# Products whose results nobody reads, put into TensorE's queue ahead of the loops and in the drain

## The chip, the cores and the metric

The kernel runs on one core of a Trainium2 chip. The metric is the device time of one execution in microseconds. The median of three runs before the change is 616.05 us (615.69 to 617.93).

## What is computed

A decoder layer over 32 batches of 100 tokens with 256 features, all in float32. Three parts follow each other, each with a residual and a layer norm:

```python
x = layernorm(x + attn(x))          # 16 heads of 16, keys and values through a latent of 64, decay by distance
x = layernorm(x + xattn(x, ctx))    # one head of 64 over 361 context rows, masked
x = layernorm(x + ffn(x))           # 16 experts, each token to its best one, at most 200 tokens each
# ffn, for the rows routed to expert e:
h = relu(buf[e] @ W1[e] + b1[e])    # 256 -> 1024
y = h @ W2[e] + b2[e]               # 1024 -> 256, then times the token's gate
```

## The kernel before

The batches are worked on in a software pipeline. A body takes two batches a turn, and `turns` (L304) runs it for u = 0 to 5 written out, then as a loop from u = 6 to 15, and then for u = 16 to 20 written out again as the drain. `b(-k)` in a body is batch 2u - k, `p(-k)` is pair u - k, and a step whose batch or pair doesn't exist does nothing. So at u = 19 a step with `b(-7)` works on batch 31, and the steps with `b(-6)` and later do nothing.

Each engine has its own copy of the body with its own steps, and semaphores tie them together. The order within an engine is the written one: a step that waits holds up all behind it. The steps of TensorE that matter here are `scores` (L570), `turn` (L585, transposes the exponents of four heads into psT[0] or psT[1]), `weigh` (L597), `turn_cross`, `weigh_cross` and `cross_out` (L668, L677, L686), `turn_x2` and `logits` (L693, L702) and `places` (L711). `places` counts with small products which slot in its expert's buffer each token of a pair takes. Helpers `ready` (L285) and `free` (L509) make a step wait for its inputs and for its PSUM bank. The bank tiles M0, M1, M2 are shared in turn by most steps; psT[1] is the fourth of the eight banks, and the experts use it again as psH[3].

Ahead of the loop TensorE does `latent`, `queries` and `keys` of the first pair. Keys and queries are split in two parts, written to DRAM (`write_keys`, L361; `send_queries`, L977) and loaded back in the layout that `scores` reads (`place_keys`, L377). The first `scores` waits for that.

Behind attention, VectorE works out the slots (`put_slots`, L1281), ScalarE writes the token's row into one of two row tiles (`put_row`, L969), and GpSimd sends the row to its slot in DRAM with an indirect DMA (`dispatch`, L1513, semaphores `o_row`). `put_row` waits for the dispatch of two batches before, `put_slots` for those of the pair before. When all 32 dispatches have landed, SyncE loads the rows of the first experts (`load_bx`, L425, issued from L468 on). The weights of the first two experts are loaded from u = 18 and 19 on.

Then `experts` (L294) runs over 16 experts. In `expert` (L800), TensorE does the first layer in 16 float32 products of 200 columns, transposes the rows of the next expert (`rows_in`, L789) and does the second layer of the expert before (`second_layer`, L818). The transposed rows are copied by ScalarE (L1048) behind its part of the evacuation of the first layer.

A float32 product appears in the profile as two passes, each with a weight load of its own.

Of the kernel before, what the change touches and what calls it, by code (L numbers as in the profile page):

```python
# [16 lines left out]
P = 128  # L17
B, S, D = 32, 100, 256
# [40 lines left out]
def decoder_kernel(nc, a, out):  # L59
    ctx = ExitStack()  # L60
    with ctx:  # L61
# [22 lines left out]
        wq = sb("wq", [P, DC, D])  # L84
# [421 lines left out]
        def _(pe):  # L506
# [14 lines left out]
            pe.wait_ge(d_wc, 1)  # L521
            pe.wait_ge(p_set, N_SET)

            def latent(p, pb, *users, ahead=False):
                if not p.live or p.first != ahead:
                    return
                ready(pe, (l_xT, p.n(16)))
                free(*users)
                for c in range(DC):
                    i = mm(pb[:, 0:2 * S], wc[:, c, :, :].rearrange("p t l -> p (t l)"), xT[:, c, :], start=c == 0, stop=c == DC - 1)  # L530
                i.then_inc(s_lat, 1)
# [14 lines left out]
            def keys(p, pb, *users, ahead=False):  # L546
                if not p.live or p.first != ahead:
                    return
                if p.first:
                    pe.wait_ge(d_wu, 5)  # L550
                ready(pe, (d_lat, p))
                free(*users)
                for o in range(DC):
                    for k in range(2):
                        i = mm(pb[:, o * 2 * S:(o + 1) * 2 * S], wukS[:, k, o * P:(o + 1) * P], latS[:, :],
                               start=k == 0, stop=k == 1)
                i.then_inc(s_k, 1)
# [27 lines left out]
            def turn(b, g):  # L585
                if not b.live:
                    return
                ready(pe, (e_exp, b, Q, g + 1))
                if g >= 2:
                    ready(pe, (e_PT, b, Q, g - 1))  # L590
                else:
                    ready(pe, (e_PT, b.back(1), Q, g + 3))
                for j in range(HQ):
                    i = pe.transpose(psT[g % 2][0:S, j * S:(j + 1) * S], pr[:, g * HQ + j, :], ident[0:S, 0:S])  # L594
                i.then_inc(s_PT, 1)
# [47 lines left out]
            def context_values(b, pb, *users):  # L643
                if not b.live:
                    return
                ready(pe, (e_kv, b))
                free(*users)
                for m, (m0, mn) in enumerate(MT):
                    i = pe.transpose(pb[0:mn, m * P:(m + 1) * P], kvT[:, m0:m0 + mn], ident)
                i.then_inc(s_vh, 1)  # L650
# [42 lines left out]
            def turn_x2(b, pb, *users):  # L693
                if not b.live:
                    return
                ready(pe, (e_x2, b))
                free(*users)
                for c in range(DC):
                    i = pe.transpose(pb[:, c * S:(c + 1) * S], x2[:, b.par, c * P:(c + 1) * P], ident[0:S, 0:S])
                i.then_inc(s_x2T, 1)  # L700

            def logits(b, pb, *users):  # L702
                if not b.live:
                    return
                ready(pe, (e_x2T, b))
                free(*users)
                for c in range(DC):
                    i = mm(pb[0:S, 0:E], x2T[:, c, :], wg[:, c, :], start=c == 0, stop=c == DC - 1)
                i.then_inc(s_lg, 1)
# [13 lines left out]
            latent(first, M1, ahead=True)  # L723
            queries(first, M0, ahead=True)
            keys(first, M2, ahead=True)
            for s_ in (d_kl, d_ql):
                pe.wait_ge(s_, 1)

            def body(u):
                b, p = functools.partial(Batch, u), functools.partial(Pair, u)  # L730
                context_values(b(-7), M0, (e_qh, b(-7)))
                turn(b(-5), 2)
                scores(b(-4), 0)
                scores(b(-4), 1)
                cross_scores(b(-7), M1, (d_lg, b(-10)), (e_x1T, b(-7)))
                context(b(-6), M0, (e_vh, b(-7)), (d_ql, p(-1)))
                cross_out(b(-8), M2, (d_z1, b(-6)), (e_o, b(-8)))
                latent(p(-1), M1, (d_B, b(-7)), (d_lat, p(-2)))
                turn(b(-5), 3)
                values(b(-3), M2, (d_z2, b(-8)), (d_z1, b(-6)), (e_v, b(-4)))  # L740
                context_values(b(-6), M0, (e_kv, b(-6)))
                scores(b(-4), 2)
                scores(b(-4), 3)
                turn(b(-4), 0)
                turn_x2(b(-9), M1, (d_lat, p(-1)), (d_B, b(-7)), (d_lg, b(-10)))
                keys(p(-1), M0, (e_vh, b(-6)), (d_ql, p(-1)))
                weigh(b(-5), 0)
                weigh(b(-5), 1)
                weigh(b(-5), 2)
                weigh(b(-5), 3)  # L750
                turn_x1(b(-6), M0, (d_kl, p(-1)), (e_vh, b(-6)))
                scores(b(-3), 0)
                turn_cross(b(-7), M1, (e_x2T, b(-9)), (d_lat, p(-1)))
                turn(b(-4), 1)
                logits(b(-9), M2, (e_v, b(-3)), (d_z2, b(-8)), (d_lg, b(-11)))
                cross_query(b(-6), M0, (e_x1T, b(-6)))
                scores(b(-3), 1)
                turn(b(-4), 2)
                weigh_cross(b(-7), M1, (e_BT, b(-7)))
                cross_scores(b(-6), M2, (d_lg, b(-9)), (e_v, b(-3)))  # L760
                out_proj(b(-5), M0, (e_qh, b(-6)))
                context(b(-5), M1, (e_o, b(-7)), (d_lat, p(-1)))
                turn(b(-4), 3)
                scores(b(-3), 2)
                cross_out(b(-7), M0, (d_z1, b(-5)), (e_vh, b(-7)))
                turn_cross(b(-6), M2, (d_B, b(-6)))
                places(p(-5), M1, (e_kv, b(-5)), (e_o, b(-7)), (e_x2T, b(-9)))
                scores(b(-3), 3)
                weigh(b(-4), 0)
                weigh(b(-4), 1)  # L770
                weigh(b(-4), 2)
                weigh(b(-4), 3)
                values(b(-2), M2, (e_BT, b(-6)), (e_v, b(-3)))
                queries(p(0), M0, (d_z2, b(-7)), (d_z1, b(-5)), (d_kl, p(-1)))
                turn(b(-3), 0)
                turn_x1(b(-5), M1, (d_pose, p(-5)), (e_kv, b(-5)))
                weigh_cross(b(-6), M2, (e_v, b(-2)), (e_BT, b(-6)))
                turn(b(-3), 1)
                turn_x2(b(-8), M1, (e_x1T, b(-5)), (d_pose, p(-5)))
                cross_query(b(-5), M0, (d_ql, p(0)), (d_z2, b(-7)))  # L780
                out_proj(b(-4), M2, (e_o, b(-6)), (e_v, b(-2)))
                logits(b(-8), M1, (e_x2T, b(-8)))

            turns(pe, body, 5)
# [4 lines left out]
            def rows_in(r, loaded):  # L789
# [5 lines left out]
                        ins = pe.transpose(psX[:, k * HALF:(k + 1) * HALF], bx[:, r, i, c * P:(c + 1) * P], ident[0:HALF, 0:HALF])  # L795
                ins.then_inc(s_bT, 1)

            rows_in(0, 16)

            def expert(v, r, old1, old2, last):  # L800
# [843 lines left out]
```

## Time and profile before

| | us |
|---|---|
| median of the runs | 616.05 |
| the profiled execution | 616.01 |
| its span, from the first to the last instruction | 614.2 |
| TensorE busy | 560.1 (91%) |
| VectorE busy | 457.8 (75%) |
| ScalarE busy | 378.0 (62%) |
| GpSimd busy | 328.4 (53%) |
| mean granted clock of TensorE | 0.953 |

The profile is of one execution. Times in it are microseconds from the start of the span. A granted clock of 1.00 is 2.4 GHz, one of 0.50 is 1.2 GHz; a value between them is a mean over a stretch with both. PE is TensorE, DVE VectorE, ACT ScalarE, POOL GpSimd, and SPq, ACTq and POOLq are the queues of SyncE, ScalarE and GpSimd. A number in brackets at the end of a row of the timeline is the time that the engine was idle ahead of it, with what released it. Matmuls are pipelined, so that a product that stands alone shows a longer time than the distance from one to the next in a row of them.

### The profile page before, as it was taken

The numbers are of one execution on the slowest core, as the hardware profiler recorded it, in microseconds if no ns is written. First come the engines' busy times: TensorE is split into PE (matmuls) and PEld (weight loads), VectorE is DVE, ScalarE is ACT, GpSimd is POOL, SyncE is SP. The second block draws the span as 40 slices with busy tenths as digits, with TensorE's granted clock in tenths as the row PEclk, the third lists the DMA queues.
The fourth block names the chain that finished last, engine by engine and source line by source line (L and its number), as shares of the span: only waits on it lengthen the run. The fifth ranks groups of instructions, "written<-read, shape, count | busy, mean of one in ns | idle before, by whom it ended". The sixth has DMA issues, their size and how long they took to land. (4 is left out here: it accounts for less than half of the span.)

```text
span 614.2 us, 19913 instructions
## 1 busy us (share of the span) xinstructions
PE 560.1 (91%) x5736; PEld 506.0 (82%) x5736; DVE 457.8 (75%) x2111; ACT 378.0 (62%) x993; POOL 328.4 (53%) x560
## 2 busy tenths in 40 slices
PE   4589999999999999999999999519999999999992
PEld 3478888888888888888888787318999999999991
DVE  3267888988988988898898986414787687687782
ACT  1147778877887887887887887414635545545530
POOL 2134465766766765766676675430345535536534
PEclk9679999999999999999999999658999999999996
DMA  7865666656547547556555634522586877877820
GB/s 206 225 175 139 194 193 201 166 148 185 158 133 194 163 134 201 157 138 183 161 143 166 180 94 163 173 76 87 181 267 212 270 253 203 279 241 222 278 70 22
DMA packets 90392, 108.03 MB, mean 176 GB/s; under 512 B 14110, under 2 KB 78419, under 8 KB 90350
## 3 DMA queue, kind: packets, MB, share of 16 engines
q1 hardware_dynamic: 82832, 99.32, 55.2%
q0 software_dynamic: 4096, 5.81, 3.2%
q10 hardware_dynamic: 3422, 2.39, 1.5%
q8 instruction: 20, 0.33, 0.2%
q14 instruction: 22, 0.18, 0.1%
HBM read 81.97 MB, written 26.32 MB: 176 GB/s over the span
## 5 line engine op out<-in xcount | busy, mean ns | idle before, releaser
L1526 POOL TENSOR_TENSOR space<-space,mx 100x400 f32<-100x400 f32 x128 | 108.6, 855 | 86.3 <-DVE mx L1155 85.6
L1155 DVE CUSTOM_DVE_ANT_0 space<-bank,cst 100x100 f32<-100x100 f32 x512 | 102.2, 256 | 10.6 <-issue 5.6
L810 PE MATMUL bank<-bxT,w 128*128 128x200 f32 x512 | 92.0, 339 | 2.1 <-ACT bxT L845 2.1
L810 PEld LDWEIGHTS bank<-bxT,w 128*128 128x128 f32 x512 | 88.7, 194 | 2.6 <-ACT bxT L845 2.6
L832 PE MATMUL bank<-w2h,hh 128*100 128x256 f32 x256 | 72.8, 285 | 0.2 <-issue 0.2
L888 ACT ACTIVATE space<-space 100x400 f32<-100x400 f32 x128 | 68.6, 537 | 7.1 <-POOL space L1526 6.9
L832 PE MATMUL bank<-w2h,hl 128*100 128x256 f32 x256 | 71.8, 281 | 0.0
L832 PE MATMUL bank<-w2l,hh 128*100 128x256 f32 x256 | 71.8, 280 | 0.0
L845 ACT ACTIVATE pT<-bank 100x400 f32<-100x400 f32 x128 | 64.4, 504 | 6.0 <-PE bank L608 5.7
L594 PE MATMUL bank<-cst,space 100*100 100x100 f32 x512 | 65.7, 251 | 0.7 <-ACT space L888 0.7
L1509 POOL TENSOR_TENSOR rs<-ve,half 100x1 f32<-100x1 f32 x96 | 53.8, 561 | 11.6 <-ACT x L912 4.3
L1063 ACT ACTIVATE space<-bank,b 128x200 f32<-128x200 f32 x64 | 23.7, 422 | 57.5 <-PE bank L810 57.5
L594 PEld LDWEIGHTS bank<-cst,space 100*100 100x100 f32 x512 | 51.7, 129 | 7.2 <-issue 2.8
L1410 DVE TENSOR_TENSOR w2l<-w,w2h 128x2048 fp32r<-128x2048 f32 x16 | 36.7, 2292 | 24.7 <-ACT w2h L845 24.7
L582 PE MATMUL bank<-kM,qS 96*100 96x200 f32 x256 | 46.5, 285 | 7.7 <-DMA kM<-keys_d 6.2
L1595 POOL TENSOR_TENSOR vef<-mvf,epst 100x2 f32<-100x2 f32 x14 | 2.7, 196 | 93.8 <-DVE mvf L1439 93.8
L845 ACT ACTIVATE hh<-space 128x400 fp32r<-128x400 f32 x64 | 34.4, 538 | 29.4 <-DVE space L1399 28.3
L1163 DVE RECIPROCAL rec<-bank 128x200 f32<-128x200 f32 x32 | 44.9, 1404 | 3.5 <-PE bank L608 3.5
L608 PE MATMUL bank<-pT,vS 100*32 100x100 f32 x1024 | 45.9, 256 | 0.0
L1517 POOL DMA_INDIRECT slots<-row,slot x32 | 34.3, 1071 | 21.0 <-issue 21.0
L608 PE MATMUL bank<-pT,onesS 100*32 100x100 f32 x1024 | 45.2, 253 | 0.0
L1399 DVE TENSOR_SCALAR space<-bank,b 128x200 f32<-128x200 f32 x64 | 24.3, 421 | 26.9 <-PE bank L810 26.3
(148 smaller groups left out, 1496.4 us busy)
## 6 DMA issues: line engine op xcount, KB each, us to landing
w<-in_w SPq DMA_DIRECT2D x32, 1024.0 KB, 8.1
cT<-in_ctxT SPq DMA_DIRECT2D x32, 361.0 KB, 3.8
keys_d<-khl SPq DMA_DIRECT2D x64, 100.0 KB, 2.5
kM<-keys_d SPq DMA_DIRECT2D x64, 100.0 KB, 2.8
queries_d<-qhl SPq DMA_DIRECT2D x60, 100.0 KB
qS<-queries_d SPq DMA_DIRECT2D x30, 200.0 KB, 3.0
slots<-empty SPq DMA_DIRECT2D x5, 650.0 KB, 4.5
space<-slots SPq DMA_DIRECT2D x16, 203.1 KB
```

What stands on the lines that cost most here:

```text
L582: i = mm(psS[g % 2][0:S, k * 2 * S:(k + 1) * 2 * S], qS[:, b.par, at, c, :], kM[:, b.par, :, at, c, :], start=True, stop=True)
L594: i = pe.transpose(psT[g % 2][0:S, j * S:(j + 1) * S], pr[:, g * HQ + j, :], ident[0:S, 0:S])
L608: i = mm(psO[rows, cols], of, pT[:, g, j, :], start=g == k == 0, stop=g == Q - 1 and k == 1, tile_position=(0, j * STRIP))
L810: i = mm(psH[q][:, (j % 2) * CAP:(j % 2 + 1) * CAP], w1[:, r, c, j * P:(j + 1) * P], bxT[:, r, c, :], start=c == 0, stop=c == DC - 1)
L832: ins = mm(psL[i] if last else psY[k][0:HALF, i * D:(i + 1) * D], h_[:, k, j, rows], w_[:, k, j, :], start=j == 0 and first, stop=j == HC ...
L845: return act.activation(dst, src, ACT.Copy)
L888: act.activation(pr[:, g * HQ:(g + 1) * HQ, :], sc[:, g * HQ:(g + 1) * HQ, :], ACT.Exp).then_inc(e_exp, 1)
L1155: i = dve.tensor_tensor_reduce(sc[:, h, :], psS[g % 2][0:S, j * S:(j + 1) * S], dec, 1.0, -3.0e38, ALU.mult, ALU.max, mx[:, h:h + 1])
L1163: dve.reciprocal(rec[:, :], psO[:, DC * S:2 * DC * S]).then_inc(d_rec, 1)
L1410: dve.tensor_tensor(w2l[:, r, :, :], w2[:, r, :, :], w2h[:, r, :, :].bitcast(F32), ALU.subtract).then_inc(d_w2, 1)
L1509: pool.tensor_tensor(rs[:, 0:1], ve[:, :], half[0:S, 0:1], ALU.pow).then_inc(s_rs, 1)
L1526: pool.tensor_tensor(quad, quad, mx[:, g * HQ:(g + 1) * HQ].rearrange("p (h o) -> p h o", o=1).broadcast_to([S, HQ, S]), ALU.subtract).the ...
```

## The change

`keep_busy(n)` puts n float32 products in TensorE's queue. They multiply two parts of the weight tile `wq` and write to psT[1]; their results are overwritten later and never read. They wait for nothing and signal nothing. They are placed:

- 3 behind the keys of the first pair, ahead of the wait for the split keys and queries;
- 9 at the beginning of the body of u = 2, ahead of the first `scores`;
- in the drain at u = 19: 5 behind `weigh_cross` of batch 31, 1 ahead of `turn_x2` and 1 ahead of `logits` of batch 30;
- at u = 20: 1 ahead of `turn_x2` and 1 ahead of `logits` of batch 31, 2 ahead of the last `places`;
- behind the drain 10, then a wait of TensorE for all dispatches (`o_row`), then 6, then the first `rows_in`.

```diff
--- before.py
+++ after.py
@@ -521,6 +521,11 @@
             pe.wait_ge(d_wc, 1)
             pe.wait_ge(p_set, N_SET)
 
+            def keep_busy(n):
+
+                for _ in range(n):
+                    mm(psT[1][:, 0:D], wq[:, 0, 0:P], wq[:, 1, :], start=True, stop=True)
+
             def latent(p, pb, *users, ahead=False):
                 if not p.live or p.first != ahead:
                     return
@@ -723,11 +728,14 @@
             latent(first, M1, ahead=True)
             queries(first, M0, ahead=True)
             keys(first, M2, ahead=True)
+            keep_busy(3)
             for s_ in (d_kl, d_ql):
                 pe.wait_ge(s_, 1)
 
             def body(u):
                 b, p = functools.partial(Batch, u), functools.partial(Pair, u)
+                if isinstance(u, int) and u == 2:
+                    keep_busy(9)
                 context_values(b(-7), M0, (e_qh, b(-7)))
                 turn(b(-5), 2)
                 scores(b(-4), 0)
@@ -742,6 +750,8 @@
                 scores(b(-4), 2)
                 scores(b(-4), 3)
                 turn(b(-4), 0)
+                if isinstance(u, int) and u == B // 2 + 4:
+                    keep_busy(1)
                 turn_x2(b(-9), M1, (d_lat, p(-1)), (d_B, b(-7)), (d_lg, b(-10)))
                 keys(p(-1), M0, (e_vh, b(-6)), (d_ql, p(-1)))
                 weigh(b(-5), 0)
@@ -752,11 +762,15 @@
                 scores(b(-3), 0)
                 turn_cross(b(-7), M1, (e_x2T, b(-9)), (d_lat, p(-1)))
                 turn(b(-4), 1)
+                if isinstance(u, int) and u == B // 2 + 4:
+                    keep_busy(1)
                 logits(b(-9), M2, (e_v, b(-3)), (d_z2, b(-8)), (d_lg, b(-11)))
                 cross_query(b(-6), M0, (e_x1T, b(-6)))
                 scores(b(-3), 1)
                 turn(b(-4), 2)
                 weigh_cross(b(-7), M1, (e_BT, b(-7)))
+                if isinstance(u, int) and u == B // 2 + 3:
+                    keep_busy(5)
                 cross_scores(b(-6), M2, (d_lg, b(-9)), (e_v, b(-3)))
                 out_proj(b(-5), M0, (e_qh, b(-6)))
                 context(b(-5), M1, (e_o, b(-7)), (d_lat, p(-1)))
@@ -764,6 +778,8 @@
                 scores(b(-3), 2)
                 cross_out(b(-7), M0, (d_z1, b(-5)), (e_vh, b(-7)))
                 turn_cross(b(-6), M2, (d_B, b(-6)))
+                if isinstance(u, int) and u == B // 2 + 4:
+                    keep_busy(2)
                 places(p(-5), M1, (e_kv, b(-5)), (e_o, b(-7)), (e_x2T, b(-9)))
                 scores(b(-3), 3)
                 weigh(b(-4), 0)
@@ -776,9 +792,13 @@
                 turn_x1(b(-5), M1, (d_pose, p(-5)), (e_kv, b(-5)))
                 weigh_cross(b(-6), M2, (e_v, b(-2)), (e_BT, b(-6)))
                 turn(b(-3), 1)
+                if isinstance(u, int) and u == B // 2 + 3:
+                    keep_busy(1)
                 turn_x2(b(-8), M1, (e_x1T, b(-5)), (d_pose, p(-5)))
                 cross_query(b(-5), M0, (d_ql, p(0)), (d_z2, b(-7)))
                 out_proj(b(-4), M2, (e_o, b(-6)), (e_v, b(-2)))
+                if isinstance(u, int) and u == B // 2 + 3:
+                    keep_busy(1)
                 logits(b(-8), M1, (e_x2T, b(-8)))
 
             turns(pe, body, 5)
@@ -795,6 +815,10 @@
                         ins = pe.transpose(psX[:, k * HALF:(k + 1) * HALF], bx[:, r, i, c * P:(c + 1) * P], ident[0:HALF, 0:HALF])
                 ins.then_inc(s_bT, 1)
 
+            keep_busy(10)
+            for i in range(2):
+                pe.wait_ge(o_row[i], 16 * (B // 2))
+            keep_busy(6)
             rows_in(0, 16)
 
             def expert(v, r, old1, old2, last):
```

## Rows read from the trace of the kernel before

**Rows 1.** The page, the span in 40 slices: TensorE's busy tenths and granted clock.

```profile
PE   4589999999999999999999999519999999999992
...
PEclk9679999999999999999999999658999999999996
```

**Rows 2.** Busy time by windows: stretch, length, each engine's busy time, clock, DMA.

```profile
0.00:13.66 13.66, 5.46 (x18) 5.27 (x19) 4.62 (x11) 0.17 (x1) 3.52 (x18) 1.00 0.79 221
...
17.07:20.49 3.42, 2.75 (x8) 2.21 (x8) 0.00 (x0) 0.00 (x0) 0.00 (x0) 0.50 0.84 217
...
23.90:30.73 6.83, 4.68 (x22) 4.58 (x23) 3.67 (x27) 1.56 (x5) 1.72 (x3) 0.50 0.91 274
30.73:34.14 3.41, 1.57 (x14) 1.16 (x13) 3.09 (x25) 1.56 (x6) 1.95 (x3) 1.00 0.36 83
34.14:40.97 6.83, 6.50 (x79) 6.03 (x80) 3.55 (x22) 2.47 (x7) 3.00 (x4) 0.50 0.57 150
...
389.12:419.85 30.73, 12.84 (x51) 11.03 (x50) 6.17 (x37) 7.74 (x19) 9.93 (x19) 0.50 0.26 77
419.85:604.17 184.32, 180.47 (x1326) 179.43 (x1324) 139.15 (x276) 90.65 (x156) 85.11 (x90) 1.00 0.68 213
```

**Rows 3.** Timeline of TensorE, start of the kernel: start, time, operation, idle before.

```profile
11.66 2.50 PE L542 MATMUL bank<-xT,wq 128*128 128x200 f32 x8
...
16.39 0.45 PE L567 MATMUL bank<-wuvS,latS 128*100 128x256 f32 x2 [1.80 <-DVE khl L1137]
16.90 2.92 PE L542 MATMUL bank<-xT,wq 128*128 128x200 f32 x8
26.05 0.99 PE L582 MATMUL bank<-kM,qS 96*100 96x200 f32 x4 [6.24 <-DMA kM<-keys_d]
...
57.38 1.51 PE L542 MATMUL bank<-xT,wq 128*128 128x200 f32 x8
```

**Rows 4.** Timeline of TensorE, first experts.

```profile
413.09 0.90 PE L795 MATMUL bank<-cst,space 100*128 100x100 f32 x4 [10.03 <-DMA space<-slots]
414.59 8.25 PE L810 MATMUL bank<-bxT,w 128*128 128x200 f32 x32 [0.59 <-ACT bxT L845]
...
424.65 5.68 PE L810 MATMUL bank<-bxT,w 128*128 128x200 f32 x32 [1.47 <-ACT bxT L845]
```

**Rows 5.** Timeline of all engines, end of the batch loop.

```profile
393.62 1.18 PE L691 MATMUL bank<-xwo,oT 65*100 65x256 f32 x2 [3.85 <-ACT oT L845]
...
396.36 0.57 PE L699 MATMUL bank<-cst,x 100*128 100x100 f32 x2 [0.70 <-DVE pose L1251]
...
397.44 0.82 PE L708 MATMUL bank<-wg,x2T 128*100 128x16 f32 x4 [0.52 <-ACT x2T L845]
...
398.62 0.57 PE L699 MATMUL bank<-cst,x 100*128 100x100 f32 x2 [0.36 <-DVE lg L1209]
...
399.79 1.07 POOL L1517 DMA_INDIRECT slots<-row,slot  x1 [1.09 <-issue]
...
401.88 0.54 PE L717 MATMUL bank<-oh,cst 100*100 100x32 f32 x2 [1.43 <-DVE oh L1243]
...
403.19 0.18 DVE L1251 TENSOR_TENSOR pose<-bank,oh 100x32 f32<-100x32 f32 x1
```

**Rows 6.** The same timeline, the load of the first expert's rows.

```profile
409.66 0.31 SPq L426 DMA_DIRECT2D space<-slots  x1
```

**Rows 7.** Timeline of TensorE, shortly before 389.12.

```profile
385.47 0.60 PE L691 MATMUL bank<-xwo,oT 65*100 65x256 f32 x2
386.57 0.36 PE L699 MATMUL bank<-cst,x 100*128 100x100 f32 x2 [0.50 <-DVE mxB L1183]
...
387.99 0.45 PE L708 MATMUL bank<-wg,x2T 128*100 128x16 f32 x4
```

**Rows 8.** Busy time by windows, ahead of a rise and ahead of a fall.

```profile
16.39:20.49 4.10, 3.37 (x10) 2.60 (x10) 0.00 (x0) 0.00 (x0) 0.00 (x0) 0.58 0.79 201
...
386.10:389.12 3.02, 1.40 (x13) 1.20 (x14) 2.48 (x13) 1.39 (x5) 1.45 (x3) 1.00 1.05 378
```

## The prediction

> **What bounds the kernel now.** I read the span in 40 slices first [rows 1]. TensorE's row stands at 9 from slice 4 on, with one hole in slices 26 and 27, and its clock row falls from 9 to 6, 5 and 8 from that hole on. So TensorE bounds the two long stretches, and between them it neither works nor has its full clock. Then I cut the span where the granted clock changes [rows 2]. The low level (0.50, which is 1.2 GHz) holds in 17.07 to 20.49, 23.90 to 30.73, 34.14 to 40.97 and 389.12 to 419.85. The last is the pause between the batch loop and the experts: 30.73 us with 12.84 us of TensorE work. All work at the low level comes to 2.75 + 4.68 + 6.50 + 12.84 = 26.77 us; at 2.4 GHz it would be about half, so 13.4 us is the ceiling of what the clock can give. The 1.00 shown ahead of 13.66 is no level that the work shows: the eight passes of 11.66 took 2.50 us, and the same eight took 2.92 us at 16.90 (low) and 1.51 us at 57.38 (high) [rows 3].
>
> **Price of one added product.** It is float32, 128x128 against 128x256, two passes. The nearest rows are the 16 float32 products with 200 columns that took 5.68 us at the high clock [rows 4], 0.355 us each, and the four of 16.90 at the low one, 2.92 / 4 = 0.73 us [rows 3]. By 256/200 columns: 0.45 us high and 0.93 us low. There are 39 of them, 18 us at the high clock, all meant to lie in pauses. They write the second half-turn bank (psT[1]), which nothing holds at those places, so they add no semaphore wait of another engine; what they can delay is only what is queued behind them on TensorE. Only PE waits on the two o_row semaphores are new, and SP passes the same wait ahead of the load that the next product needs anyway.
>
> **Ahead of the loops: 3 and 9 products.** Three come after keys(first), at 14.6, in the idle 1.80 us that ends at 16.39 [rows 3]. High: 3 x 0.45 = 1.35 us, hidden. Low: 2.8 us, one too many, but the products behind it (values, queries of the second pair) end long before the pause of 6.24 us that the key loads end at 26.05 [rows 3]. So this costs nothing here, and it can keep the fall at 17.07 from coming: the four query products then take 1.5 instead of 2.9 us, and end near 18.4 rather than 19.8. Nine more from 18.4 last 9 x 0.45 = 4.0 us, to 22.4, and leave 3.6 us idle ahead of 26.05. Will the clock still be high then? After an idle 1.47 us it stayed high (424.65, [rows 4]); the idle stretch from 19.8 on was followed by a fall at 23.90 [rows 2]; 3.6 us lies nearer to the second. If it stays high until 26.05, work of 4.68 us up to 30.73 can halve, 2.3 us at most, and less arrives, since TensorE then waits for VectorE in 31 to 34 (1.57 us of work in 3.41 [rows 2]) and falls again. Bounds for this part: a gain of 2.3 us, a loss of (19.8 + 9 x 0.93) - 26.05 = 2.1 us, where all nine run low behind late queries. I take a gain of 0.3 us.
>
> **In the drain, the chain that sets its end.** From 393.62 the order is: cross_out of batch 31, residual, pose of pair 14, turn_x2(30), x2T, logits(30), lg, slots of pair 14, dispatch at 399.79, whose landing frees the row tiles for pair 15, whose dispatch ends at the slots load of 409.66, and that at 413.09 [rows 5, 6]. TensorE's pieces on it are 1.18, 0.57 and 0.82 us at the low clock [rows 5]; the same took 0.60, 0.36 and 0.45 us at the high one [rows 7]. At the high clock the chain is shorter by 0.58 + 0.21 + 0.37 = 1.16 us. The places of pair 15 (401.88) come earlier too and aren't the last to arrive.
>
> Does the clock rise in time? Five products go in behind weigh_cross(31), in the 3.85 us wait that ends at 393.62 [rows 5]. They start near 389.8, low, and 393.6 - 389.8 = 3.8 us is covered with work. The rises in the trace came after 3.37 us of work in 4.10 (20.49), 4.68 us (30.73) and 419.85 - 414.59 = 5.26 us [rows 2, 4, 8]; so a rise in or just after the pause is likely. If they all ran low they would end at 389.8 + 4.65 = 394.4, 0.8 us late; with a rise on the way they end before 393.6. The single ones (two ahead of turn_x2 and logits of batch 30, two of batch 31, then two together ahead of the last places) stand in the pauses ahead of 396.36, 397.44, 398.62, the logits behind it, and 401.88: 0.70, 0.52, 0.36, much the same again, and 1.43 us [rows 5]. At 0.45 us they are covered but for 0.1; at 0.93 they push the chain by 0.2 + 0.4 + 0.6 + 0.5 = 1.7 us. I take a gain of 1.0 us for this chain, bounds +1.16 and -1.7 - 0.8 = -2.5.
>
> Ten products follow the last pose (403.19 [rows 5] less 1.16, so about 402) and take 4.5 us high. Then PE waits for the last dispatch, which now comes near 408.5 (409.66 less 1.1). Six more take 2.7 us, to 411.2, and the slots land 413.09 - 409.66 = 3.4 us after their load is issued, near 411.9: covered at the high clock. If the idle 2 us ahead of the six brings a fall, as the one at 389.12 came after 1.40 us of work in 3.02 [rows 8], they run partly low, up to 5.6 us, and end between 411.2 and 414.1.
>
> **The first expert's first layer.** It took 8.25 us, of which 5.26 us at the low clock; the second one took 5.68 us [rows 4]. High from its first product it saves 8.25 - 5.68 = 2.6 us. What is late next is the evacuation: the second expert's products waited 1.47 us for ACT's bxT, which follows the last quarter of the first layer [rows 4]. That chain starts from TensorE's last quarter in either case, so it moves with it and the 2.6 us pass. Behind it the experts are TensorE work with hardly a pause (180.47 us busy in 184.32 [rows 2]), so a shift goes to the end whole. rows_in (0.90 us low) could give 0.4 us more; against that I set the six products that may be late, and count both as nothing. Bounds: +3.0, and -2.2 (six late to 414.1, no rise).
>
> **Sum.** 0.3 + 1.0 + 2.6 = 3.9 us. The profiled execution took 616.01 us (span 614.2 and 1.8 around it), which is the median of the runs, 616.05. Forecast: 616.0 - 3.9 = 612.1 us.
>
> The Trainium skill ("TensorE: Matmul & The Clock Gate", Part 1 on the HAM clock gate) advises for modelling that the ramp costs under 1% of a typical kernel's span. This trace does not agree: 13.4 us is 2.2% of 614.2. By that rule the whole gain would be at most an estimated 6.1 us, a time of 609.9.
>
> **Rivals.**
> 1. The first products hold the clock too: 26.05 to 30.73 runs high. For it: both pauses are filled but for 3.6 us. Against: that remainder, and the wait for VectorE that follows. 616.0 - 2.0 - 1.0 - 2.6 = 610.4 us, up to 0.8 us less with rows_in and the six on time. Chance 0.22.
> 2. The clock rises in the drain but is lost again in a pause behind the ten, and the first layer starts low. The rise then comes in it somewhat sooner than after 5.26 us. Gain 1.0 on the chain and up to 1 in the layer less the late six: 615 us. Chance 0.18.
> 3. Slower: the products run at the low clock and stand in the queue ahead of what the chain needs. Its place is the single ones and the six: 0.8 + 1.7 + 2.2 = 4.7 us late, plus up to 2.1 ahead of the loop; it decides where no rise comes before 396. Against: in each of the four stretches at the low level the clock rose while TensorE was working without a pause. 616.0 + 2.6 to 4.7, so 618.6 to 620.7 us. Chance 0.05.
> 4. It doesn't do what it says: TensorE gains in the drain, but the shift is taken up by something with its own pace, the weight loads or the dispatches. The loads for the first experts are issued before the pause; the dispatches follow the slots, which move. 616 us. Chance 0.05.
>
> **How the numbers follow.** Forecast case 0.50, with 611.4 to 613.4 of its own (rows_in and the six on time, or the chain at half its gain). With rival 1 at 0.22 and rival 2 at 0.18, the range of 8 in 10 reaches from 609.8 to 615.6. A measurement of this kernel can tell about 0.5%, 3.1 us, from no change: faster is below 612.9. Of the forecast case about 0.40 lies there, and rival 1 whole: 0.62. Within 0.5%: 0.10 of the forecast case, rival 2 and rival 4: 0.33. Slower: 0.05.
>
> **What would show it.** In the profile after: a granted clock of 1.00 from about 393 through the whole first layer of the first expert, that layer's 32 passes in about 5.7 us; cross_out at 0.6 us; the slots load about 1.1 us earlier. Ahead of the loop, the query passes of 16.90 in 1.5 us, and the first scores still at about 26.05, since the key loads set it. Wrong it would be if the clock between 400 and 420 shows 0.50 for more than 4 us, if a useful product waits behind added ones (cross_out later than 393.7), or if the experts' stage does not start earlier by what its first layer gained.

## The result, and the profile after

The changed kernel takes 614.61 us (median of 20 runs, 612.13 to 617.36), the kernel before 616.14 us beside it (20 runs). The ratio, estimated from all runs, is 0.9965, with a 95% interval of 0.995 to 0.998. It isn't the quotient of the two medians, which is 0.9975 and lies in the same interval. Every ratio below is estimated in the same way, against runs of the kernel before made beside it, and differs from the quotient of the medians by up to 0.0012. The gain is real, but at 0.25 to 0.35% it lies within the half per cent that counts as no change here. The forecast was 612.1 us; the range, 609.8 to 615.6, holds the time, and the case to which 0.62 was given, faster by over 0.5%, did not come.

The page of the profiled execution (614.04 us, span 612.2) answers rows 1. These are TensorE's busy tenths and its clock in 40 slices:

```profile
PE   4799999999999999999999999787999999999992
...
PEclk9969999999999999999999999889999999999997
```

The hole in slices 26 and 27 is filled and the clock there is 8 to 9 where it was 5 to 8. At the start one slice has gone from 6 to 9 and the next from 7 to 6.

The windows between the changes of the granted clock (stretch, length, busy time of each engine, clock, DMA share) answer rows 2:

```profile
14.00:27.66 13.66, 9.39 (x50) 7.87 (x49) 2.93 (x11) 2.18 (x5) 0.00 (x0) 1.00 0.73 192
27.66:41.31 13.65, 12.21 (x106) 10.45 (x105) 9.01 (x64) 5.59 (x14) 6.70 (x8) 0.50 0.61 159
...
389.47:392.88 3.41, 3.41 (x12) 2.96 (x13) 0.76 (x4) 0.00 (x0) 2.13 (x4) 0.50 0.68 216
392.88:403.12 10.24, 7.54 (x43) 4.92 (x41) 4.70 (x26) 4.12 (x11) 5.07 (x11) 1.00 0.13 37
403.12:406.54 3.42, 3.18 (x8) 2.58 (x9) 0.95 (x8) 1.83 (x5) 1.26 (x3) 0.50 0.17 46
```

In the drain the low level holds for 2 x 3.4 us instead of 30.7. At the start it now comes later, from 27.66, and stays longer: 12.21 us of work are done at it, against 4.68 + 6.50 = 11.2 us after 23.90 in rows 2.

The timeline of TensorE at the start, against rows 3 (L527 are the added products, L547 the queries, here of the second, third and fourth pair, L587 the first scores):

```profile
17.09 1.62 PE L547 MATMUL bank<-xT,wq 128*128 128x200 f32 x8
18.54 4.05 PE L527 MATMUL bank<-wq 128*128 128x256 f32 x18
26.34 0.62 PE L587 MATMUL bank<-kM,qS 96*100 96x200 f32 x4 [3.75 <-DMA kM<-keys_d]
...
39.51 2.41 PE L547 MATMUL bank<-xT,wq 128*128 128x200 f32 x8
...
57.65 1.51 PE L547 MATMUL bank<-xT,wq 128*128 128x200 f32 x8
```

The queries of the second pair took 1.62 us and not 2.92. This pair of profiles alone doesn't show that the three products did it, since the queries ran high in the second profile of the kernel before too (below). Over all fourteen profiles it does look so: in the eight with full-width products ahead of the queries these took 1.51 to 1.62 us every time, in the six others 1.52 to 2.92. The nine end at 22.6, and 3.75 us stay idle ahead of the first scores, which the key loads let start at 26.34, 0.3 us later than before.

All engines at the end of the batch loop, against rows 5 and 6:

```profile
394.92 0.68 PE L696 MATMUL bank<-xwo,oT 65*100 65x256 f32 x2 [0.97 <-ACT oT L869]
...
397.17 0.36 PE L704 MATMUL bank<-cst,x 100*128 100x100 f32 x2 [0.59 <-DVE pose L1275]
...
398.05 0.49 PE L713 MATMUL bank<-wg,x2T 128*100 128x16 f32 x4
...
400.26 1.07 POOL L1541 DMA_INDIRECT slots<-row,slot  x1 [0.76 <-issue]
...
410.13 0.31 SPq L426 DMA_DIRECT2D space<-slots  x1
```

The same operations of TensorE take 0.68, 0.36 and 0.49 us, where rows 5 have 1.18, 0.57 and 0.82. From cross_out of batch 31 (394.92) to the load of the slots (410.13) it is 15.21 us; it was 409.66 - 393.62 = 16.04. But cross_out itself starts 1.30 us later than before. It isn't held up by the products: TensorE was idle for 0.97 us ahead of it, waiting for ScalarE.

TensorE behind it, against rows 4:

```profile
410.20 2.83 PE L527 MATMUL bank<-wq 128*128 128x256 f32 x12 [0.72 <-DMA slots<-row,slot]
414.27 0.56 PE L815 MATMUL bank<-cst,space 100*128 100x100 f32 x4 [1.24 <-DMA space<-slots]
415.43 5.68 PE L834 MATMUL bank<-bxT,w 128*128 128x200 f32 x32 [0.59 <-ACT bxT L869]
...
422.92 5.68 PE L834 MATMUL bank<-bxT,w 128*128 128x200 f32 x32 [1.47 <-ACT bxT L869]
```

The first layer of the first expert takes 5.68 us and not 8.25, and the wait behind it is again 1.47 us. The second expert starts at 422.92 instead of 424.65, 1.73 us earlier. That is the sum of these parts: +1.30 (cross_out later), -0.83 (the chain), +0.71 (the slots land 414.27 - 410.13 = 4.14 us after their load, not 3.43), -0.34 (transposes at the high clock), -2.57 (the layer). So the two gains that were forecast are there, 3.7 us with the transposes, and 2.0 us were given back in places that the forecast had taken as fixed.

One part of the 1.30 us lies at the entry of the batch loop. ScalarE's copy of a row, at u = 6, waits for the landing of the first dispatch. In ScalarE's timeline of before and of after:

```profile
114.36 0.45 ACT L845 ACTIVATE row<-x 100x256 f32<-100x256 f32 x1
```
```profile
115.22 0.42 ACT L869 ACTIVATE row<-x 100x256 f32<-100x256 f32 x1 [0.43 <-DMA slots<-row,slot]
```

### The profile page after: what moved, and what is told of

Same layout as the page of the kernel before. It is cut to its first block and busy times, and to the rows that moved or that the text cites. A ratio compares the mean times of both kernels' runs of the same rounds, so it can differ in the third digit from the quotient of the medians.

```text
span 612.2 us, 20070 instructions
## 1 busy us (share of the span) xinstructions
PE 575.0 (94%) x5814; PEld 516.0 (84%) x5814; DVE 457.7 (75%) x2111; ACT 378.0 (62%) x993; POOL 328.1 (54%) x560
## 5 line engine op out<-in xcount | busy, mean ns | idle before, releaser
L834 PE MATMUL bank<-bxT,w 128*128 128x200 f32 x512 | 89.4, 333 | 2.1 <-ACT bxT L869 2.1
L834 PEld LDWEIGHTS bank<-bxT,w 128*128 128x128 f32 x512 | 86.1, 190 | 2.4 <-ACT bxT L869 2.4
L587 PE MATMUL bank<-kM,qS 96*100 96x200 f32 x256 | 47.0, 287 | 4.8 <-DMA kM<-keys_d 3.7
L645 PE MATMUL bank<-cT,xwkv 128*128 128x361 f32 x128 | 44.1, 467 | 0.0
```

Of the source, the lines that this page charges most:

```text
L587: i = mm(psS[g % 2][0:S, k * 2 * S:(k + 1) * 2 * S], qS[:, b.par, at, c, :], kM[:, b.par, :, at, c, :], start=True, stop=True)
L645: i = mm(pb[:, 0:M], xwkv[:, c, :], cT[:, b.par, c, :], start=c == 0, stop=c == DC - 1)
L834: i = mm(psH[q][:, (j % 2) * CAP:(j % 2 + 1) * CAP], w1[:, r, c, j * P:(j + 1) * P], bxT[:, r, c, :], start=c == 0, stop=c == DC - 1)
```

## The experiments

Theory 1: the clock gains what was forecast in the drain, nothing at the start, and what was given back are waits for DMAs that differ from one execution to the next. Theory 2: the added products themselves make the DMAs late. The first four kernels tell how much each half of the change does and how far executions of one kernel differ. Of each one the same three pieces were read from the timeline: from cross_out(31) to the slots load ("chain"), from there to the first transposes ("landing"), and from the first pass of the first layer to the next transposes ("layer"). For before they are 16.04, 3.43 and 422.67 - 414.59 = 8.08 us, for after 15.21, 4.14 and 5.52 us.

### The kernel before, once more

> The kernel before, profiled once more. Theory 1 (the state in which the clock meets the work differs from one execution to the next): the granted clock changes at other places than in the first profile, the first expert's first layer takes another time between 5.7 and 9 us, and the load of the slots lands after between 3 and 4.3 us in this kernel too. Theory 2 (the added products make the DMAs of the drain land later): here, without products, the slots load takes 3.4 us from its issue to the first transposes again, and the landing of the dispatch that holds ScalarE ahead of cross_out of batch 31 ends as in the first profile.

It took 615.46 us. Chain 16.02, landing 3.11, layer 7.62 us. So the layer's 8.08 us of the first profile was a slow one: where the clock rises within it differs. The landing did not rise above 3.4 without the products. And the start differs too. The queries of the second pair ran at the high clock here, with no product ahead of them:

```profile
17.66 1.52 PE L542 MATMUL bank<-xT,wq 128*128 128x200 f32 x8
```

### The changed kernel, once more

> The changed kernel, profiled once more and timed. Theory 1: the first layer takes 5.7 us or somewhat more, the chain from cross_out(31) to the slots load 15.2 us (16.0 in the kernel before), and the slots load lands after 3 to 4.3 us, not always 4.1. Ratio 0.996 to 0.998. Theory 2: it takes 4.1 us again, 0.7 us more than without the products.

614.54 us (10 runs), ratio 0.9967 (0.9949 to 0.9984). Chain 15.66, landing 4.61, layer 7.20 us. TensorE's timeline and a window of its clock:

```profile
416.01 0.57 PE L815 MATMUL bank<-cst,space 100*128 100x100 f32 x4 [1.71 <-DMA space<-slots]
417.17 7.36 PE L834 MATMUL bank<-bxT,w 128*128 128x200 f32 x32 [0.59 <-ACT bxT L869]
```
```profile
418.06:421.47 3.41, 3.41 (x12) 3.41 (x11) 0.00 (x0) 1.28 (x3) 0.00 (x0) 0.50 0.15 49
```

In this execution the clock fell at 418.06, inside the layer, after the wait of 1.71 us ahead of the transposes. That is close to the second rival of the forecast, seen in one of two executions; the rival had the layer start low, and here it started high and fell 0.9 us later. The late landing came again, and later still: 4.61 us. That speaks for theory 2, against the first. The chain missed its expectation of 15.2 us: the clock was low from 397.58 to 404.41, among the steps of the drain.

### Only the products ahead of the loops

```diff
-            keep_busy(10)
-            for i in range(2):
-                pe.wait_ge(o_row[i], 16 * (B // 2))
-            keep_busy(6)
...
-                    keep_busy(5)
```

All products of the drain are taken out.

> Only the 3 and 9 products ahead of the loop. Theory 1: the clock is high until about 28 us, and the batch loop still begins no earlier; TensorE is low from 28 to about 41 as before, so ratio 0.998 to 1.001 and no change in the drain. Rival: the first products gain what they were put there for, 1 us or more: ratio below 0.998.

618.13 us (12 runs), ratio 1.002 (1.0003 to 1.0036): slower than before, if by little, and just above the 0.998 to 1.001 that theory 1 expected. Chain 16.04, landing 3.12, layer 7.83 us. From the first scores to the queries of the third pair it takes 13.18 us, where the two profiles of before have 13.30 and 12.77. The first half of the change gains nothing. Its row of ScalarE at the entry of the loop waits longest of those shown:

```profile
116.01 0.42 ACT L869 ACTIVATE row<-x 100x256 f32<-100x256 f32 x1 [1.45 <-DMA slots<-row,slot]
```

### Only the products of the drain

```diff
-            keep_busy(3)
...
-                    keep_busy(9)
```

> Only the products of the drain, ahead of its steps and behind it. Theory 1: the whole gain of the change, ratio 0.994 to 0.998, with the first layer near 5.7 us and the chain from cross_out(31) to the slots load near 15.2 us. Rival (the start gives half or more): ratio above 0.998.

614.60 us (8 runs), ratio 0.9959 (0.9939 to 0.9979). Chain 15.13, landing 3.21, layer 5.52 us. The whole gain of the change is in the drain. The landing is short again, though the products of the drain are all there. So it isn't their work that makes it late.

### Where the late landing comes from

The DMA view of after, cut to the landing (410.13 to 414.27), lists a queue that the same view of before (409.66 to 413.09) doesn't have, q8, which carries instructions:

```profile
q1 hardware_dynamic: 609, 0.61, 47.6%
q8 instruction: 1, 0.02, 2.4%
```

One packet of 0.02 MB, just behind the load's issue. Each added product is four instructions, so the products move the point of TensorE's stream at which its next piece of code is fetched. Theory F: in the changed kernel that fetch falls into the load of the slots. (The profile names the queue only as one of instructions. That the packets are TensorE's code is read from the runs: the edits below change TensorE's stream alone, and the packet moves with them.) Two kernels move it without changing anything else, or change everything else and leave it. The first has products of 16 columns:

```diff
-                    mm(psT[1][:, 0:D], wq[:, 0, 0:P], wq[:, 1, :], start=True, stop=True)
+                    mm(psT[1][:, 0:16], wq[:, 0, 0:P], wq[:, 1, 0:16], start=True, stop=True)
```

> The changed kernel with each added product cut from 256 columns to 16: the same instructions at the same places of TensorE's stream, nearly no work. If the gain is the clock's, it goes: the first layer takes 7.5 us or more again, the chain from cross_out(31) to the slots load 16.0 us. Theory F (the added instructions move one fetch of TensorE's code into the load of the slots): the code transfer falls into the load here too, and the first transposes start 4.1 to 4.6 us after the load's issue; ratio 1.000 to 1.003, a little slower than before. Rival (the late landing is chance, or comes from the products' own reads): 3.1 to 3.4 us, ratio 1.000.

618.40 us (12 runs), ratio 1.0026 (1.0005 to 1.0048). Chain 16.02, layer 7.75, landing 3.77 us, with the code packet in it. The landing is later than in the kernel before, but less so than the 4.1 to 4.6 us that theory F expected:

```profile
412.41 2.72 PE L527 MATMUL bank<-wq 128*128 128x16 f32 x12 [1.34 <-DMA slots<-row,slot]
416.11 0.93 PE L815 MATMUL bank<-cst,space 100*128 100x100 f32 x4 [0.98 <-DMA space<-slots]
417.63 7.92 PE L834 MATMUL bank<-bxT,w 128*128 128x200 f32 x32 [0.59 <-ACT bxT L869]
```
```profile
q1 hardware_dynamic: 519, 0.52, 45.3%
q8 instruction: 1, 0.02, 2.4%
```

With the work taken out, the clock's gain is gone and the cost of the instructions stays. The second kernel writes most pairs of products as one of 512 columns (in all 16 products or 64 instructions fewer, 5 products of them ahead of the loop, 3 in the drain and 8 in the ten and the six; that count holds, where the expectation has another):

```diff
-            keep_busy(10)
+            keep_busy_wide(5)
...
-            keep_busy(6)
+            keep_busy_wide(3)
```

> The changed kernel with most pairs of products written as one product of 512 columns: the same time of work in 46 fewer products' worth of instructions at the point of the slots load. Clock as in the changed kernel (first layer 5.7 us). Theory F: the code transfer falls behind the slots load, near 416, the transposes start 3.1 to 3.4 us after the load's issue, and the time is 0.7 to 1 us below the changed kernel: ratio near 0.995. Rival: 4.1 to 4.6 us again, ratio as the changed kernel's, 0.9965.

613.45 us (12 runs), ratio 0.9959 (0.9943 to 0.9975). The changed kernel's two ratios, 0.9965 and 0.9967, lie inside this interval, so the whole time doesn't show whether the earlier landing is gained. The profile does show the landing itself. The fetch is at 416.75, behind the transposes. Chain 15.22, landing 2.95, layer 5.52 us:

```profile
410.78 2.81 PE L532 MATMUL bank<-wq 128*128 128x512 f32 x6 [2.33 <-DMA slots<-row,slot]
413.66 0.56 PE L823 MATMUL bank<-cst,space 100*128 100x100 f32 x4
```

One thing went the other way in wide. A fetch at 112.78 fell into the landing of the first dispatch at the entry of the batch loop, and ScalarE's wait there was the longest of all profiles, 1.87 us. That a fetch makes this wait longer isn't shown: in drain_only ScalarE waited 1.09 us with the fetch 3.6 us behind the dispatch's issue, in after only 0.43 us with the fetch 1.3 us behind it.

The last kernel of this row is narrow without its 12 products ahead of the loops:

```diff
-            keep_busy(3)
...
-                    keep_busy(9)
```

> The kernel narrow (products of 16 columns) without the 12 ahead of the loops: TensorE's stream is 48 instructions shorter ahead of the slots load, and nothing else of weight changes. Theory F: the code transfer falls behind the slots load, near 416 to 418, and the first transposes start 3.1 to 3.4 us after the load's issue (3.8 in narrow); chain from cross_out(31) to the slots load 16.0 us, first layer near 7.7 us, ratio 0.999 to 1.001. Rival (the added instructions as such make the landing late): 3.8 us or more, ratio 1.002 or above.

616.40 us (12 runs), ratio 0.9995 (0.9979 to 1.001). The fetch is just ahead of 418, the chain 16.02, the layer 7.52 us, and the landing 3.06:

```profile
415.84 0.93 PE L815 MATMUL bank<-cst,space 100*128 100x100 f32 x4 [0.27 <-DMA space<-slots]
417.36 7.69 PE L834 MATMUL bank<-bxT,w 128*128 128x200 f32 x32 [0.59 <-ACT bxT L869]
```

Theory F stands as the account of the landing, from one profile of each kernel (two of before and of after). Over all fourteen profiles the three with the code packet in the load have landings of 3.77, 4.14 and 4.61 us, the eleven others 2.87 to 3.43, 3.1 in the mean. The Trainium skill ("DMA: Bandwidth & Descriptors", section "Issuing engines are not separate DMA queues") says that the DMAs which the scalar, sync and gpsimd engines start run on the same 16 DMA engines and interleave. The landings fit the same between the load of the slots and the code's queue q8: 3.77 to 4.61 us where the two met, 2.87 to 3.43 elsewhere.

### Only the products behind the drain

```diff
-                    keep_busy(1)
...
-                    keep_busy(5)
...
-                    keep_busy(2)
```

All products of the drain's steps are taken out, and those ahead of the loops as well.

> Only the ten products, the wait and the six behind the drain. Theory 1: the first layer runs high (5.7 us, a gain of about 2 us), the steps of the drain stay low, the chain from cross_out(31) to the slots load 16.0 us as before. Ratio 0.996 to 0.998. If the chain's 0.8 us in the changed kernel came from the products in the drain, drain_only stays below this one by 0.8 us.

613.88 us (12 runs), ratio 0.9961 (0.9942 to 0.998). Chain 16.03, landing 3.14, layer 5.51 us. In the profile the ten and the six run as one piece:

```profile
405.59 8.68 PE L527 MATMUL bank<-wq 128*128 128x256 f32 x32 [0.97 <-DVE pose L1275]
414.34 0.56 PE L815 MATMUL bank<-cst,space 100*128 100x100 f32 x4
```

They start low and end at 414.3, just when the slots have landed. The layer's gain needs nothing of the products in the drain. The chain's 0.83 us does (15.1 to 15.2 us with them at full width, 16.0 without, in every profile but after_again, where the clock fell in between, 15.66), but it doesn't show in the times: 613.88 against 614.60 us, with intervals of 0.004 in the ratio.

### What the start could give

> The changed kernel with 16 instead of 9 products ahead of the first scores, and 2, 4, 1 and 1 more in the waits of the second pair's body (into the bank that attention's sums use only later). Theory 1 says that the start gained nothing because the clock fell again near 28 in the changed kernel: here it stays high up to the loop, the work of 34 to 41 takes about half, and TensorE reaches the queries of 57 us 2 to 3 us earlier. Ratio 0.992 to 0.994. Rival (the start is bound by the loads and by the other engines' chain, not by TensorE): the queries come less than 0.7 us earlier, ratio 0.996 or above.

Its edit, on top of the changed kernel (psO is the bank of attention's sums, not in use until `weigh` of batch 0):

```diff
-                    keep_busy(9)
+                    keep_busy(16)
...
+                if isinstance(u, int) and u == 2:
+                    keep_busy(2, psO)
                 turn(b(-4), 0)
...
+                if isinstance(u, int) and u == 2:
+                    keep_busy(4, psO)
                 scores(b(-3), 1)
+                if isinstance(u, int) and u == 2:
+                    keep_busy(1, psO)
                 turn(b(-4), 2)
...
+                if isinstance(u, int) and u == 2:
+                    keep_busy(1, psO)
                 turn(b(-4), 3)
```

609.61 us (6 runs), ratio 0.9896 (0.9876 to 0.9917). The timeline of TensorE and a window over the fill of the pipeline:

```profile
18.64 7.07 PE L527 MATMUL bank<-wq 128*128 128x256 f32 x32
26.56 0.62 PE L587 MATMUL bank<-kM,qS 96*100 96x200 f32 x4 [0.85 <-DMA kM<-keys_d]
...
31.24 1.92 PE L527 MATMUL bank<-wq 128*128 128x256 f32 x8
32.86 0.48 PE L587 MATMUL bank<-kM,qS 96*100 96x200 f32 x2
...
37.08 1.51 PE L547 MATMUL bank<-xT,wq 128*128 128x200 f32 x8
...
54.32 1.51 PE L547 MATMUL bank<-xT,wq 128*128 128x200 f32 x8
```
```profile
26.50:37.10 10.60, 10.25 (x125) 8.95 (x126) 8.10 (x69) 4.49 (x11) 5.94 (x8) 1.00 0.78 205
```

From the first scores to the queries of the third pair it is 10.52 us and not 13.17. The clock is high all the way. The queries of the fourth pair come at 54.32 and not at 57.65, 3.33 us earlier, which is a little more than the 2 to 3 us expected, and the ratio is below the 0.992 to 0.994 expected.

Not all of this ratio is the clock's at the start. The longer stream moves the fetch of code as well, to 396.8, out of the load of the slots. The landing is 3.42 us here, against 4.14 and 4.61 in the changed kernel, so 0.7 to 1.2 us come from there, out of some 4.3 us between the two kernels' ratios. The same holds for the next two kernels (fetch at 403.7 and 401.4, landing 3.00 and 2.87 us), so their ratios don't show the clock's gain alone; the stretches do.

The changed kernel had filled too little of one pause and nothing of the other; two kernels do one of the two each. First the pauses in the body alone, with nine products ahead of it:

```diff
-                    keep_busy(16)
+                    keep_busy(9)
```

> The kernel hot_start with 9 instead of 16 products ahead of the first scores; the eight in the waits of the second pair's body stay. If the pause that the nine leave open is what loses the clock, it falls near 26 to 28 and the stretch from the first scores to the third pair's queries takes 12 us or more (13.2 in the changed kernel, 10.5 in hot_start), ratio 0.994 to 0.997; the eight then run low in part and may cost some tenths. If the waits inside the body are what matters, the stretch stays near 10.5 us and the ratio near 0.990.

612.54 us (7 runs), ratio 0.9936 (0.9906 to 0.9966), at the edge of what was expected. The stretch takes 12.52 us:

```profile
26.68 0.99 PE L587 MATMUL bank<-kM,qS 96*100 96x200 f32 x4 [4.09 <-DMA kM<-keys_d]
...
39.20 1.51 PE L547 MATMUL bank<-xT,wq 128*128 128x200 f32 x8
...
56.44 1.51 PE L547 MATMUL bank<-xT,wq 128*128 128x200 f32 x8
```

The clock fell at 25.6, in the 4.09 us of idle time ahead of the scores, and was up again from 32.4. Then the other way, sixteen products on the changed kernel and none in the body:

```diff
-                    keep_busy(9)
+                    keep_busy(16)
```

> The changed kernel with 16 instead of 9 products, nothing in the waits of the second pair's body. If holding the clock until the first scores is enough, the stretch to the third pair's queries takes near 10.5 us and the ratio is near 0.990. If the waits at 31 to 34 us lose the clock again, it falls near 31 to 34, the stretch takes 12 to 13 us and the ratio is 0.993 to 0.996.

613.56 us (10 runs), ratio 0.9952 (0.9932 to 0.9972). The stretch takes 12.41 us:

```profile
26.47 0.62 PE L587 MATMUL bank<-kM,qS 96*100 96x200 f32 x4 [0.71 <-DMA kM<-keys_d]
...
32.51 0.65 PE L587 MATMUL bank<-kM,qS 96*100 96x200 f32 x2 [1.46 <-DVE mx L1179]
...
38.88 1.53 PE L547 MATMUL bank<-xT,wq 128*128 128x200 f32 x8
...
56.13 1.51 PE L547 MATMUL bank<-xT,wq 128*128 128x200 f32 x8
```

Here it holds up to 32 us and is lost in the waits for VectorE. Against the 13.17 of after, the one half alone gives 0.65 us of the stretch, the other 0.76, both together 2.65. That looks as if one half without the other bought little. But the stretch ends where the third pair's queries start, and in after these still ran low, 2.41 us long and not 1.51. Taken to the start of the fourth pair's queries, the stretch is 31.31 us in after, 29.76 in hot_9, 29.66 in sixteen and 27.76 in hot_start. So the halves give 1.55 and 1.65 us and both together 3.55, little more than their sum. The ten profiles of kernels with neither half lie between 30.05 and 32.18 us, so that a half's share is known to about 1 us only. In the whole times neither half is told apart from the changed kernel: the intervals overlap with its 0.995 to 0.998.

The last one adds products of the tile of ones in the first wait of all:

```diff
+            pe.wait_ge(p_set, 1)
+            for _ in range(16):
+                mm(psT[1][:, 0:P], ones[:, :], ones[:, :], start=True, stop=True)
             pe.wait_ge(d_wkv, 1)
```

> The kernel hot_start with 16 more products of 128 columns, of the tile of ones, in the wait of 7.6 us ahead of TensorE's first product. The chain from there to the first keys (7.6 to 14.6 us, 2.0 + 1.7 + 2.5 + 0.7 us of TensorE work) ran at the low clock in every kernel so far, though the page shows 1.00. If the clock rises in the wait, the first scores come 1.5 to 2.5 us earlier than 26.5 and the ratio is 0.986 to 0.988. If it does not, or the weight loads set the time, the scores stay near 26.5 and the ratio at 0.990; at the low clock the 16 products last 6.8 us and delay nothing by more than 0.3.

608.95 us (6 runs), ratio 0.9887 (0.9864 to 0.991):

```profile
1.02 5.36 PE L518 MATMUL bank<-ones 128*128 128x128 f32 x32 [1.02 <-POOL epst L1520]
7.71 1.10 PE L522 MATMUL bank<-early 128*128 128x64 f32 x8 [1.33 <-DVE early L1144]
...
13.40 1.77 SPq L366 DMA_DIRECT2D keys_d<-khl  x4
...
25.58 0.59 PE L590 MATMUL bank<-kM,qS 96*100 96x200 f32 x4 [0.77 <-DMA qS<-queries_d]
```

The first products take 1.10 us and not 1.97. The keys leave for DRAM at 13.40, where they left at 15.84 in the kernel before and at 16.44 in hot_start. But the first scores come only about 1 us earlier, at 25.58, and not the 1.5 to 2.5 us expected: the load named ahead of them is now that of the queries. The queries pass over ScalarE, whose load of a table ends at 14.88 here and at 14.71 in hot_start, so that their way is probably the late one next; no run tests it. The time is the lowest of all, 7 us below the kernel before, but its ratio misses the 0.986 to 0.988 expected, and its interval and that of hot_start overlap.

## Why the prediction was right or wrong

**The range.** The measured time, 614.61 us, lies in the range but outside the 611.4 to 613.4 that the forecast case had for itself. The range reached so far for rival 2, with its 615 us. Of that rival only a part came, in one of two profiles; the rest of the shortfall is a late landing that no rival named. So that the range holds the time is partly luck. The gain was forecast at 3.9 us; it is 1.5 us by the medians and 2.2 by the ratio.

**What bounds the kernel.** It held. The pauses and the clock in them were the right place. The ceiling of 13.4 us counts only work behind 13.66. The 5.46 us of work ahead of it ran low too, as the prediction itself read from its rows, and hot_zero took part of its gain there. The best kernel has gained about 7 us.

**The price of a product.** Forecast 0.45 us high. It is 2.83 us for six and 4.05 us for nine, so 0.45 to 0.47 us each with the tail, as forecast. The ten behind the drain took 6.13 us and not 4.5, since the clock was low from 403.12 to 406.54, but they ended ahead of the wait and held nothing up. A product of 16 columns, in narrow at the low clock, took 0.45 us as well (2.72 for six).

**The start, +0.3.** The mechanism was right up to the fall (held through the queries, idle 3.75 us, against 3.6 forecast, then lost, at 27.66). The size was not: the alone-standing half measured 1.002, nothing gained or a little lost. The step that failed: the pause ahead of the scores was named, but a bound of 2.3 us was put on holding the clock, from the work up to 30.73 alone. The pause at 31 to 34 was read as a reason why little could be had, not as the second one to fill. hot_start gained 2.65 us up to the third pair's queries and 3.55 us up to the fourth's. Rival 1 (the work from 26.05 to 30.73 all high) did not come: it ran low from 27.66.

**The chain, +1.0.** Measured 0.83 us where the clock held and 0.38 where it didn't. The clock was up from 392.88, ahead of cross_out of batch 31. TensorE's three pieces became shorter by 0.50 + 0.21 + 0.33 = 1.04 us, so that 0.2 us were lost again beside them; 0.1 was forecast for the single products. cross_out came later than the 393.7 that the prediction gave as a sign of being wrong, but it waited for ScalarE and not for added products.

**The first layer, +2.6.** 2.56 us in the profile pair. The term was mis-sized all the same: the forecast took one execution's 8.25 us for the kernel's. In the five profiles where the layer ran low from its start (the two of before, start_only, narrow and narrow_drain) it took 8.08, 7.62, 7.83, 7.75 and 7.52 us, 7.76 in the mean; in the two of the changed kernel 5.52 and 7.20, 6.36 in the mean. That makes 1.4 us. Rival 2 (lost again, the layer low), to which 0.18 was given, came in one of two in a milder form: lost 0.9 us into the layer.

**The step that failed most** is the sentence that the products can delay only what is queued behind them on TensorE. They also move the fetches of TensorE's code, and one moved into the load that the experts wait for: 4.14 and 4.61 us where the two profiles of before have 3.43 and 3.11, so 1.1 us in the mean. This term of the sum stood at nothing. "The slots land 3.4 us after their load is issued" was taken as a constant.

**Sum on average.** Layer 1.4, chain 0.6 (the mean of 0.83 and 0.38), transposes 0.3, landing -1.1: 1.2 us, against 1.5 us between the medians and 2.2 by the ratio. This is worked out from two profiles of each kernel; that each term shows in the whole time to its full size wasn't measured.

**What stays open.** The rest of the 2.0 us that the profile pair gave back is the later cross_out. It comes at 393.62 and 393.92 in the two profiles of before and at 394.69 to 396.76 in the eight of changed kernels without the products of hot_start, hot_9, sixteen or hot_zero. Three of these eight, drain_only, end_only and narrow_drain, have nothing added ahead of the drain and still come at 395.17 to 396.76, so the work of the products at the start isn't the cause. Part of it is the wait for the first dispatch at the loop's entry, 0 to 1.9 us long in the profiles. Whether added code makes that wait longer wasn't settled; start_only and narrow, both slower than before with the 12 products' instructions ahead of the loop, leave it possible.

**Rival 3** (products in the way at the low clock) did not come: even in end_only, where they started low, they ended with the landing.

## What to carry to other kernels

Fill a pause to its end: nine products that left 3.75 us of a pause open gained nothing (1.002), sixteen held the clock through it. Where a second pause follows, fill it as well; here each of the two gave 1.6 us up to the fourth pair's queries and both 3.55. Measure a gain of the clock over the whole stretch that ran low, and from several executions, since where the clock rises within a stretch differs from one to the next. And instructions that do no work still take code: look in the DMA view for the code transfers near a load that something waits for. Few, wide products move the code least. In wide they brought the landing back to 2.95 us, though its whole time can't be told from the changed kernel's.

## What was not expected of the hardware

A transfer of 0.02 MB of code beside a load of 0.2 MB went with a landing 0.7 to 1.5 us later (3.77 to 4.61 us against a mean of 3.1). A product of 16 columns keeps TensorE for 0.45 us, as long as one of 256 at the high clock; the passes each load 128 columns of weights. With those, TensorE was busy from 406.65 to 411.1 in narrow and the granted clock stayed at 0.50 through the layer's start. The profile shows a granted clock of 1.00 from the start of the span in every kernel, but the work of the first 12 us ran low in thirteen of the fourteen profiles: the first products took 1.97 us. In hot_zero they took 1.10 us, behind the sixteen products on the tile of ones.
